# Another order for the 32 head pairs of a causal attention in an fp32 two-layer transformer kernel

**Profile.** The page is one execution under the profiler, slowest core; times in us unless marked ns, Lnnn a source line. Parts: engine busy times, 40 slices in busy tenths (PEclk is TensorE's granted clock), DMA queues, the critical chain, the costliest instruction groups (busy, mean ns, idle before and its releaser), DMA issues.

```text
span 989.6 us, 17011 instructions
## 1 busy us (share of the span) xinstructions
PE 856.6 (87%) x5944; PEld 572.4 (58%) x5944; DVE 664.9 (67%) x1574; ACT 429.3 (43%) x624; POOL 237.2 (24%) x279
## 2 busy tenths in 40 slices
PE   3789989898758989887898999979999989999997
PEld 2568787787736878764654554435444445444444
DVE  5653847657577574756267588857888877878961
ACT  3331322323033232222243466535666655666775
POOL 3751725525144242422121011100101000000010
PEclk9799999899869999999768799959999979989999
DMA  9000000000121121231212112211212112111000
GB/s 307 2 0 2 0 2 0 1 1 1 57 93 65 64 82 61 93 123 57 80 56 76 36 61 63 61 33 55 63 37 69 56 41 63 42 42 42 1 2 23
DMA packets 26241, 49.81 MB, mean 50 GB/s; under 512 B 3312, under 2 KB 12272, under 8 KB 25376
## 3 DMA queue, kind: packets, MB, share of 16 engines
q1 hardware_dynamic: 26160, 48.72, 15.6%
HBM read 33.77 MB, written 14.81 MB: 49 GB/s over the span
## 4 chain that ended last, share of the span: by engine, by line
PE 59%; DVE 20%; issue 9%; ACT 4%; DMA 2%; POOL 2%; SPq 0%; DVEq 0%; ACTq 0%; POOLq 0%
PE bank L768 15%; PE bank L728 14%; PE bank L436 11%; PE pairB L436 5%; PE pairA L436 5%; DVE mxp L1165 5%; PE pairB L748 3%; PE pairA L748 2%; DMA qs<-mT 1%; PE bank L777 1%; DVE tg L1028 1%; DVE hr L1033 1%; DVE stat L940 1%; DVE xn L949 1%; DVE hr L1151 1%
## 5 line engine op out<-in xcount | busy, mean ns | idle before, releaser
L1165 DVE TENSOR_REDUCE mxp<-bank 128x1 f32<-128x512 f32 x384 | 243.3, 683 | 36.2 <-PE bank L728 35.1
L728 PE MATMUL bank<-ks,qs 48*128 48x512 f32 (+3 forms) x640 | 236.0, 438 | 34.2 <-DVE mxp L1165 12.8
L915 ACT ACTIVATE pr<-pairA 128x1024 f32<-128x1024 f32 (+1 forms) x160 | 150.3, 939 | 156.8 <-PE pairA L748 155.9
L728 PEld LDWEIGHTS bank<-ks,qs 48*128 48x128 f32 x640 | 112.4, 200 | 146.5 <-issue 137.4
L768 PE MATMUL bank<-pr,vv 128*32 128x256 f32 (+1 forms) x2304 | 181.1, 402 | 0.0
L1304 POOL TENSOR_SCALAR_AFFINE_SELECT pr<-pr 128x256 f32<-128x256 f32 x128 | 51.6, 408 | 459.7 <-ACT pr L915 459.4
L915 ACT ACTIVATE pr<-pairB 128x1024 f32<-128x1024 f32 (+2 forms) x160 | 136.0, 850 | 24.2 <-PE pairB L748 18.6
L1170 DVE CUSTOM_DVE_ANT_0 junk<-bank,cmask 128x128 bf16<-128x128 f32 (+3 forms) x256 | 117.4, 485 | 31.3 <-PE bank L728 30.3
L748 PE MATMUL pairA<-qs,ks 49*128 49x512 f32 (+1 forms) x320 | 106.5, 461 | 7.4 <-DMA qs<-mT 7.2
L768 PEld LDWEIGHTS bank<-pr,vv 128*32 128x32 f32 x2304 | 69.3, 115 | 71.9 <-issue 35.3
L748 PE MATMUL pairB<-qs,ks 49*128 49x512 f32 (+2 forms) x320 | 86.4, 402 | 3.4 <-ACT pr L915 2.5
(11 more groups left out here) (150 smaller groups left out, 1155.0 us busy)
## 6 DMA issues: line engine op xcount, KB each, us to landing
ks<-scr_k SPq DMA_DIRECT2D x16, 392.0 KB
scr_q<-qks SPq DMA_DIRECT2D x24, 256.0 KB
scr_k<-qks SPq DMA_DIRECT2D x24, 256.0 KB
qs<-scr_q SPq DMA_DIRECT2D x64, 96.0 KB
ks<-scr_k SPq DMA_DIRECT2D x16, 294.0 KB
ks<-scr_k SPq DMA_DIRECT2D x16, 196.0 KB
out_y<-yo SPq DMA_DIRECT2D x16, 128.0 KB, 1.7
ks<-scr_k SPq DMA_DIRECT2D x16, 98.0 KB
```

The costliest lines, as they stand in the source:

```text
L728: pe.matmul(bank_of(step)[:, 0:w], qs[slot][rows, tiles(i)], k_stack(j, p)[rows, c * BLK:c * BLK + w], start=True, stop=True).then_inc(S[" ...
L915: act.activation(pr[:, g % 4, :, off:], gu[g % 2][:, :, off:], ACT.Exp, scale=QK_SCALE)\
L1165: dve.tensor_reduce(to, scores[:], AX_X, ALU.max).then_inc(S["mx_red"], 1)
```

**Starting point.**

| what | value |
|---|---|
| median of 3 runs | 990.37 us (984.56 to 991.95) |
| the profiled execution: its time, its span | 991.33 us, 989.6 us |
| mean granted TensorE clock | 0.922 |
| PE busy (matmul) | 856.6 us, 87% |
| DVE busy | 664.9 us, 67% |
| ACT busy | 429.3 us, 43% |
| POOL busy | 237.2 us, 24% |
| chain that ended last | PE 59%, DVE 20%, issue 9%, ACT 4%, DMA 2% |
| maxima of full blocks, L1165 | DVE 384 x 683 ns, 243.3 us |
| exponentials, L915 | ACT 320, 286.3 us |

**Reference program.**

```python
def _L1_attn_ref(x, W_q, W_dkv, W_uk, W_uv, W_o_w, W_o_b):
    q = (x @ W_q.T).reshape(b, s, N_HEADS, HEAD_DIM).transpose(0, 2, 1, 3)
    c_kv = x @ W_dkv.T
    k = (c_kv @ W_uk.T).reshape(b, s, N_HEADS, HEAD_DIM).transpose(0, 2, 1, 3)
    v = (c_kv @ W_uv.T).reshape(b, s, N_HEADS, HEAD_DIM).transpose(0, 2, 1, 3)
    scores = jnp.einsum('bhqd,bhkd->bhqk', q, k)
    causal = jnp.arange(s)[:, None] < jnp.arange(s)[None, :]
    scores = jnp.where(causal, -jnp.inf, scores)
    attn = jax.nn.softmax(scores / np.sqrt(HEAD_DIM).astype(np.float32), axis=-1)
    ctx = jnp.einsum('bhqk,bhkd->bhqd', attn, v).transpose(0, 2, 1, 3).reshape(b, s, d)
    return ctx @ W_o_w.T + W_o_b
...
x = x + _L1_attn_ref(xn, ...) + _L1_ffn_ref(xn, ...)
```

**Change tried.** The steps are taken in another order: the eight pairs of block 1, the eight of block 2, then (3, p) and (0, p) in turns for p = 0 to 4, then (3, 5), (3, 6), (3, 7), and (0, 5), (0, 6), (0, 7) last. Slots, parities and waits follow the place of a step in this order instead of 8j + p. The pace of the maxima is set over a whole group (a (3, p) with its (0, p), or the last four steps) instead of over one step. The three steps whose maxima are woven into stage 2 are now of block 1, with 16 units each instead of 8, and four units instead of two are put at each of the twelve hooks. The loads of the first four steps use halves of two tiles that are free by then. The final projection is now that of block 0, and the one of block 3 comes before it.

```diff
-LEADS = (8, 8, 8, 8)
+LEAD = 8
...
-            plan += [("ld", 0, p) for p in range(EARLY)]
+            plan += [("ld", *s) for s in STEPS[:EARLY]]
...
+HEADS_FIRST = [[(1, p)] for p in range(PAIRS)] + [[(2, p)] for p in range(PAIRS)]
+GROUPS = HEADS_FIRST + [[(3, p), (0, p)] for p in range(5)] + [[(3, 5)], [(3, 6)], [(3, 7), (0, 5), (0, 6), (0, 7)]]
+STEPS = [s for group in GROUPS for s in group]
+TURN = {s: n for n, s in enumerate(STEPS)}
+FINISH = [s[0] for s in STEPS if s[1] == PAIRS - 1]
...
-    steps = [(j, p) for j in range(NB) for p in range(PAIRS)]
+    steps = STEPS
...
+    goals, n = [], 0
+    for group in GROUPS:
+        count = sum(TPB * (j + 1) for j, _ in group)
+        until = n + len(group)
+        after = (ends[until] if until < len(steps) else len(maxima)) - ends[n]
+        goals += [ends[n] + LEAD + k * after // count for k in range(count)]
+        n = until
     for n, s in enumerate(steps):
         count = TPB * (s[0] + 1)
         for kt in range(count):
-            after = ends[n + 1] - ends[n] if n + 1 < len(steps) else 0
-            goal = min(len(maxima), ends[n] + LEADS[s[0]] + kt * after // count)
+            goal = min(len(maxima), max(goals.pop(0), ends[n] + LEAD))
...
-    plan += turns + products + [x for _, x in extras]
-    plan += [("cx", *steps[-1]), ("ct", *steps[-1]), ("fa", NB - 1, 0)]
+    final = steps[-1][0]
+    plan += turns + products + [("cx", *steps[-1])] + [x for _, x in extras] + [("ct", *steps[-1]), ("fa", final, 0)]
...
-    loads = [s for s in plan3 if s[0] == "ld" and s[1] == 0 and s[2] < NSTK]
-    first = [("sxd", 0, 0, kt) for kt in range(TPB)]
+    loads = [("ld", *s) for s in STEPS[:NSTK]]
+    first = [s for s in plan3 if s[0] in ("sx", "sxd")][:TPB]
...
-            plan += take(2)
+            plan += take(4)
...
         def k_stack(j, p):
-            return ks[p % NSTK] if j else ks01[:, p % 2, tiles(p // 2, BLK)]
+            n = TURN[j, p]
+            return ks[n % NSTK] if n >= NSTK else ks01[:, n % 2, tiles(n // 2, 2 * BLK)]
...
         def wait_stacks(eng, j, p):
-            s = j * PAIRS + p
+            s = TURN[j, p]
...
                 elif step[0] == "ld":
                     _, j, p = step
-                    s = j * PAIRS + p
+                    s = TURN[j, p]
                     if p == 0:
-                        for which in range(2):
-                            sp.wait_ge(S[f"staged{j}{which}"], STAGED)
+                        for b in range(j + 1):
+                            for which in range(2):
+                                sp.wait_ge(S[f"staged{b}{which}"], STAGED)
```

More of the change, by code:

```diff
@@ L215, in stage3_plan @@
                         extras += [(batch + CT_LATER, (kind, j, i)) for i in range(TPB) for kind in ("fa", "fb")]
-    plan += turns + products + [x for _, x in extras]
-    plan += [("cx", *steps[-1]), ("ct", *steps[-1]), ("fa", NB - 1, 0)]
+    final = steps[-1][0]
+    plan += turns + products + [("cx", *steps[-1])] + [x for _, x in extras] + [("ct", *steps[-1]), ("fa", final, 0)]
     for i in range(TPB):
-        plan += [("fa", NB - 1, i + 1)] * (i + 1 < TPB) + [("fb", NB - 1, i)]
+        plan += [("fa", final, i + 1)] * (i + 1 < TPB) + [("fb", final, i)]
     return plan
@@ L229, in whole_plan @@
     plan2, plan3 = stage2_plan(), stage3_plan()
-    loads = [s for s in plan3 if s[0] == "ld" and s[1] == 0 and s[2] < NSTK]
-    first = [("sxd", 0, 0, kt) for kt in range(TPB)]
+    loads = [("ld", *s) for s in STEPS[:NSTK]]
+    first = [s for s in plan3 if s[0] in ("sx", "sxd")][:TPB]
     plan3 = [s for s in plan3 if s not in loads + first]
-    cut = plan3.index(("mx", 0, EARLY, 0, 0, 0))
+    cut = plan3.index(("mx", *STEPS[EARLY], 0, 0, 0))
     head = [s for s in plan3[:cut] if s[0] in ("mx", "mr", "mt")]
@@ L557, in _ @@
                     if s >= NSTK:
-                        jj, pp = divmod(s - NSTK, PAIRS)
+                        jj, pp = STEPS[s - NSTK]
                         wait(sp, "s_done", ("sxd", jj, pp, TPB * (jj + 1) - 1))
@@ L722, in _ @@
                     _, j, p, i, c, e = step
-                    slot = (j * PAIRS + p) % NSTK
+                    slot = TURN[j, p] % NSTK
                     wait_stacks(pe, j, p)
@@ L733, in _ @@
                     wait_bank(pe, step)
-                    pe.transpose(bank_of(step)[0:2 * TPB, 0:P], mall[:, (j * PAIRS + p) % 2, :], ident[:])\
+                    pe.transpose(bank_of(step)[0:2 * TPB, 0:P], mall[:, TURN[j, p] % 2, :], ident[:])\
                         .then_inc(S["m_turned"], 1)
@@ L737, in _ @@
                     _, j, p, kt = step
-                    slot = (j * PAIRS + p) % NSTK
+                    slot = TURN[j, p] % NSTK
                     off = max(0, kt - TPB * j) * P
-                    wait_row(pe, j * PAIRS + p)
+                    wait_row(pe, TURN[j, p])
                     if scores >= 2:
@@ L757, in _ @@
                     wait(pe, "p_masked" if own[0] == "sxd" else "p_exp", own)
-                    if kt == 0 and (j or p):
+                    if kt == 0 and TURN[j, p]:
                         wait(pe, "cx_out", before(step, ("cx",)))
@@ L776, in _ @@
                     for t in range(2):
-                        mm = pe.transpose(bank_of(step)[:, tiles(t)], cxT[:, p % 2, tiles(t)], ident[:])
+                        mm = pe.transpose(bank_of(step)[:, tiles(t)], cxT[:, TURN[j, p] % 2, tiles(t)], ident[:])
                     mm.then_inc(S["cx_turned"], 1)
@@ L783, in _ @@
                     for k in range(KD):
-                        mm = pe.transpose(bank_of(step)[:, tiles(k)], cx[:, j % 2, i, tiles(k)], ident[:])
+                        mm = pe.transpose(bank_of(step)[:, tiles(k)], cx[:, FINISH.index(j) % 2, i, tiles(k)], ident[:])
                     mm.then_inc(S["fin_turned"], 1)
@@ L919, in _ @@
                     wait(act, "pv_done", ("pv", j, p, TPB * (j + 1) - 1))
-                    s = j * PAIRS + p
+                    s = TURN[j, p]
                     if s >= 2:
-                        wait(act, "cx_turned", ("ct", *divmod(s - 2, PAIRS)))
-                    act.activation(cxT[:, p % 2, :], bank[0][:, 0:2 * P], ACT.Copy).then_inc(S["cx_out"], 1)
+                        wait(act, "cx_turned", ("ct", *STEPS[s - 2]))
+                    act.activation(cxT[:, s % 2, :], bank[0][:, 0:2 * P], ACT.Copy).then_inc(S["cx_out"], 1)
                 elif kind == "fa":
@@ L1162, in _ @@
                     wait(dve, "mx_done", step)
-                    to = mxp[:, (j * PAIRS + p) % 2, TPB * e + i, c:c + 1]
+                    to = mxp[:, TURN[j, p] % 2, TPB * e + i, c:c + 1]
                     if c < j:
@@ L1173, in _ @@
                     _, j, p = step
-                    s = j * PAIRS + p
+                    s = TURN[j, p]
                     wait(dve, "mx_red", ("mx", j, p, TPB - 1, j, 1))
                     if s >= 2:
-                        wait(dve, "m_turned", ("mt", *divmod(s - 2, PAIRS)))
+                        wait(dve, "m_turned", ("mt", *STEPS[s - 2]))
                     dve.tensor_reduce(mall[:, s % 2, :], mxp[:, s % 2, :, 0:j + 1], AX_X, ALU.max).then_inc(S["m_all"], 1)
@@ L1186, in _ @@
                         wait(dve, "cx_norm", prev)
-                    if j >= 2:
-                        wait(dve, "fin_turned", ("fa", j - 2, TPB - 1))
-                    dve.reciprocal(rden[:, p % 2, :, :], den).then_inc(S["cx_rden"], 1)
+                    rank = FINISH.index(j)
+                    if rank >= 2:
+                        wait(dve, "fin_turned", ("fa", FINISH[rank - 2], TPB - 1))
+                    dve.reciprocal(rden[:, TURN[j, p] % 2, :, :], den).then_inc(S["cx_rden"], 1)
                     wait(dve, "cx_rden", step)
                     for t in range(2):
-                        to = cx[:, j % 2].rearrange("p (h t) (g d) -> p t g h d", t=2, d=DH)[:, t, 2 * p:2 * p + 2]
-                        scale = rden[:, p % 2, t, :].rearrange("p (e h) -> p e h", e=2).unsqueeze(3)\
+                        to = cx[:, FINISH.index(j) % 2].rearrange("p (h t) (g d) -> p t g h d", t=2, d=DH)[:, t, 2 * p:2 * p + 2]
+                        scale = rden[:, TURN[j, p] % 2, t, :].rearrange("p (e h) -> p e h", e=2).unsqueeze(3)\
                             .broadcast_to([P, 2, 2, DH])
@@ L1201, in _ @@
                     _, j, i = step
-                    n = TPB * j + i
+                    n = TPB * FINISH.index(j) + i
                     wait(dve, "fin_done", step)
@@ L1206, in _ @@
                     o = bank_of(step)
-                    dve.tensor_tensor(yo[:, i % 2, :], o[:, 0:D], x[:, n, :], ALU.add).then_inc(S["fin_sum"], 1)
+                    dve.tensor_tensor(yo[:, i % 2, :], o[:, 0:D], x[:, TPB * j + i, :], ALU.add).then_inc(S["fin_sum"], 1)
         @block.gpsimd
```

**Outcome.** Slower: a run takes 5.3% more time than it did.

The changed kernel takes 1045.02 us (median of 4 runs, 1037.15 to 1053.36). The ratio to the kernel before is 1.0532, with a 95% interval of 1.0450 to 1.0613. It is slower by some 53 us, where 16 us less were forecast. The profiled execution took 1045.88 us, over a span of 1044.2 us; the mean granted clock fell from 0.922 to 0.892.

What follows compares the result with a forecast made beforehand. It took TensorE's dense work in long steps as fixed, with gains only where TensorE is slow or idle: 11 + 3 + 2 = 16 us off 990.4, or 974 us, range 958 to 989 us.

Steps and rivals of the forecast that it cites:

- the tail: At the end, 960 to 975 us, VectorE does nothing; filling that time with short maxima gives 2 or 3 us.
- the dense stretch: Long steps, 880 to 920 us: TensorE busy 37.92 of 40 us, VectorE 34.30; no order makes that shorter.
- the opening: VectorE idles around the end of stage 2; 24 more maxima there gain 3 us, less what denser hooks cost.
- The first step: Block 0 to 1, 530 to 560 us: slow passage goes, 11 us gained; block 1 to 2 passage stays.
- The way to the other side: Ten switches at 1.5 us by mask and row-DMA latency, longer clock fall at opening: 996 us; over 1% slower 0.08.

**Why the prediction was wrong.**

The prediction was 974 us, from 990.4 us, by a sum of three gains: 11 us for the slow passage from block 0 to block 1 that the new order drops, 3 us for maxima moved under stage 2, and 2 us at the tail. The kernel took 1045 us.

**The main cause: the keys of block 3 are loaded too late in the mixed part, about 41 us in the profiled execution.** There are four slots, and a step's load waits for the scores of the step four places earlier. In the old order the four places were four long steps, of 21.5 us each. In the mix every second place is a short step of block 0, the slot comes free late, and the maxima, which run ahead of the scores by more than a short step has, ask for the new stack one short step after its load was issued. TensorE stood still for the load four times, 16.9 us in all, 4.2 us each, and the clock fell with it: behind the first wait it stayed at 0.50, the lower level of 1.2 GHz, for some 5 us, behind the others for some 20, 30 and 20 us. When only 512 of the 2048 key columns were loaded for four of these steps (the rest was left out, and the stack kept an earlier pair's keys), and nothing else was changed, the waits went but for 0.4 us and the clock stayed at 1.00 in all but one 10 us window (0.83) of the four groups. A group of a long and a short step took 28.6 us instead of 38.8, and the kernel took 1003.7 us, 41 us less. When the same blocks were taken without mixing, with whole loads, it took 1000.1 us. The size is not fixed: with the same four waits, but three or two units of maxima at each hook of stage 2, the four groups took 142.9 and 157.6 us, against 155.2 in the changed kernel and 114.3 with short loads, so the late loads cost 29 to 43 us, by how long the low clock lasts. This is the step of the prediction that failed: it had no term for the loads at all. It counted the work of each engine in the dense stretch and found that no order makes it shorter, and didn't ask whether an order can make it longer.

**The second cause: the opening, a term with the right name and the wrong sign and size.** The prediction gave 3 us of gain for the maxima under stage 2, "less what the denser hooks cost". The first score for an exponential came 36.1 us later. Part of that seems to be the work itself: with two units at each hook, as before, it came 16.4 us later (one run), as much as the 24 more reductions take at 0.684 us each; these are then not to be done later. The other 19.7 us came with the grouping in fours and the lower clock in its train: from 440 to 470 us it was 0.51 to 0.67, where the kernel before had 0.91 to 1.00. Three banks are there, and the fourth unit waits 0.9 to 2.6 us for a read that stands behind other work in VectorE's queue. From 430 us to the first score TensorE waited 21.1 us for VectorE, in the kernel before 7.9 us. Four at a hook in the old kernel, with its 29 units unchanged, moved the first score by 10.1 us; three instead of four in the changed kernel brought it back by 12.8 us. How the 19.7 us divide between these waits and the clock is not shown. The prediction looked at VectorE's idle time at 470 to 490 us, behind the hooks, and not at the hooks, where TensorE is the one that waits.

**The first step held, but its gain was smaller.** It said that the dip at 530 to 560 us would go and that the one from block 1 to block 2 would stay. Both happened: the clock is 1.00 from 530 to 550 us, and 0.50 from 610 to 620 us. Block 1 took 91.3 us from its first score to the end of its last (512.8 to 604.1), where the kernel before took 108.0 us from the end of block 0 (535.0 to 643.0); how much of this is the passage and how much the maxima already done, no run divides. What the new order brings in all is what is left of the profiled spans: 1044.2 - 989.6 = 54.6 us is 41.0 for the loads, 36.1 for the opening, 16.4 back for the maxima already done, and so some 6 us less for the order itself. The order 1, 2, 3, 0 without mixing had its first score 33.6 us late and ended 8 us behind the kernel before by the medians, which leaves 33.6 - 16.4 - 8 = 9 us, but only 1.1 us behind by the profiled spans, which leaves 16 us. These are differences of sums, no measurement of the gain: 6 us for the changed kernel and 9 to 16 us without mixing, where 11 + 2 were forecast for the passage and the tail. The tail didn't get shorter at its very end: from the start of the last score to the end of the span it took 16.8 us (from 1027.4), in the kernel before 12.3 us (from 977.3). Where the rest went is open. In particular, with short loads, the maxima of two steps instead of three under stage 2, and three units a hook, the kernel only came level with the kernel before (0.9978, 0.9941 to 1.0014), with a new slow stretch at its opening.

**The way to the other side was named with the wrong cause.** The prediction put a slower outcome at 996 us, by the latency of masks and of the row of maxima at each switch. In the mixed part TensorE waited 2.1 us for a row of maxima, once, and 0.2 us for a mask. With short loads a long and a short step took 28.6 us together, against 21.5 us for a long step and 6.5 us for a short one in the old order (by the spacing of their loads). So a group costs about what its two steps cost apart, and no gain from mixing shows: the unmixed order took 1000.1 us, the mixed one with short loads 1003.7 us.

**What a stall costs.** A group lost 10 us on average, of which 4.2 us are the wait; the windows behind it put the rest down to half clock. In its section HAM oscillation — how this bites in real kernels, the Trainium skill's page TensorE: Matmul & The Clock Gate describes a loop whose waits for DMA throttle the clock again in every round; the trace agrees, with four waits and a clock of 0.50 behind each. The same page of the Trainium skill says, under What's actually happening, that activity releases the throttle; here the clock stayed at 0.50 for up to 30 us in which TensorE was recorded as busy, as the last section shows.

**What to carry to other kernels.**

A ring of slots is a distance in steps; what covers a load is a distance in time. Before mixing short steps among long ones, add up the time between a slot's release and its next use, and set it against issue to landing of the largest load (here some 9 us against one short step of 6 us). Work woven into another stage should be counted against the buffers at each hook, not only against the engines' idle time: one unit more than there are banks makes TensorE wait for another engine's queue. And a short stall on TensorE is to be priced with the slow clock behind it: here waits of 17 us made a loss of 29 to 43 us.

**What the chip showed that was not expected.**

The clock stayed at its lower level while TensorE was busy all the time. In the changed kernel, behind the third late load:

```profile
870.00:880.00 10.00, 10.00 (x52) 4.67 (x55) 5.55 (x14) 4.35 (x6) 0.00 (x0) 0.50 0.03 9
880.00:890.00 10.00, 10.00 (x63) 4.56 (x55) 5.73 (x15) 4.04 (x5) 0.00 (x0) 0.50 0.00 1
890.00:900.00 10.00, 10.00 (x61) 4.83 (x55) 5.32 (x11) 3.99 (x4) 0.00 (x0) 0.50 0.01 2
```

TensorE is busy 30.00 of 30 us at 0.50. By that number it is a full engine. VectorE and ScalarE, which depend on it, show with 5.3 to 5.7 and 4.0 to 4.4 us in 10 how little gets through: at full clock, from 820 to 860 us with short loads, they were busy 7.3 to 9.0 and 6.2 to 6.7 us in 10. Why the clock didn't rise in this stretch, no run here tells.
